# The turn of the routing scores behind nine parts of the shared network instead of two

## What was changed

The link with the mask keeps its place before part 1 but no longer has the turn of the scores behind it. Six empty links follow, and a link with the turn alone, so that the turn stands behind part 0 of the second block. Every later link, from the first count to the first gathers, moves by seven parts: the row numbers from part 5 of block 5 to part 4 of block 6.

```diff
-            links = [([("affinity", 1), ("rank", SEEN // 8)], []), ([("mask",)], [("score_turn",)])]
+            links = [([("affinity", 1), ("rank", SEEN // 8)], []), ([("mask",)], [])]
+            links += [([], [])] * 6 + [([], [("score_turn",)])]
             links += [([("count", i)], [("total", i)]) for i in range(len(BITS))]
             links += [([("final",)], [("final_total",)]), ([("choose",)], [("place",)]), ([("number",)], [("slots_turn",)]),
                       ([("slots",)], [])]
```

## What the kernel has to compute

```
shared_sum = vmap(_ffn)(flat_x, shared_w1, shared_w2).sum(0)
aff = sigmoid(flat_x @ gate_w + expert_bias)
_, topk_idx = top_k(aff, 2)
mask = (topk_idx[:, :, None] == arange(7)).any(axis=1)
score = where(mask, aff, -1.0).T
_, sel_idx = top_k(score, 585)
kept = take_along_axis(mask.T, sel_idx, axis=1)
w = where(kept, take_along_axis(aff.T, sel_idx, axis=1), 0.0)
out = vmap(_ffn)(flat_x[sel_idx], routed_w1, routed_w2)
routed_sum = zeros_like(flat_x).at[sel_idx].add(out * w[:, :, None])
```

## The kernel as it stood

| what | us |
|---|---|
| time, median of 3 (range) | 2166.25 (2163.31 to 2168.48) |
| the profiled execution's own time | 2170.76 |
| its span in the trace | 2169.0 |
| TensorE busy in the span | 1983.4 (91%) |
| VectorE busy | 1480.5 (68%) |
| ScalarE busy | 780.6 (36%) |
| GpSimd busy | 634.6 (29%) |

### Its profile

How to read it: one execution, slowest core, us unless ns; L and a number is a source line. 1 busy time by engine, 2 the same in 40 slices (tenths; PEclk the granted TensorE clock), 3 DMA queues, 4 the chain that set the end, 5 groups by cost and what they waited for, 6 DMA issues and landing times. The chain is left out here.

```text
span 2169.0 us, 35148 instructions
## 1 busy us (share of the span) xinstructions
PE 1983.4 (91%) x13798; PEld 1673.0 (77%) x13798; DVE 1480.5 (68%) x2847; ACT 780.6 (36%) x1548; POOL 634.6 (29%) x459
## 2 busy tenths in 40 slices
PE   5799999999999999799999999699999998988997
PEld 3477877877877878699999999477777777767886
DVE  5788888888888886455555555378866866784663
ACT  3544444444444443222222222345544443222332
POOL 1433333333333332000000000477655730002453
PEclk9699999999999999899999999799999986999999
DMA  4211111112112104132222221545433434325674
GB/s 123 84 49 60 59 59 61 67 60 74 63 60 67 61 31 137 49 107 98 98 98 98 98 98 40 200 147 161 143 124 123 131 127 138 117 78 175 149 178 68
DMA packets 111750, 214.64 MB, mean 99 GB/s; under 512 B 14242, under 2 KB 34786, under 8 KB 110562
## 3 DMA queue, kind: packets, MB, share of 16 engines
q1 hardware_dynamic: 104194, 195.30, 26.9%
q0 software_dynamic: 7392, 17.11, 3.9%
HBM read 136.11 MB, written 76.34 MB: 98 GB/s over the span
## 5 line engine op out<-in xcount | busy, mean ns | idle before, releaser
L1344 PE MATMUL psum<-kv,toep 128*128 128x288 f32 x1280 | 330.7, 421 | 43.4 <-ACT yx L1392 26.8
L1344 PEld LDWEIGHTS psum<-kv,toep 128*128 128x128 f32 x1280 | 250.8, 197 | 120.7 <-ACT yx L1392 32.4
L162 PE MATMUL psum<-xn_t_h,w_gate_h 128*128 128x256 f32 x768 | 232.8, 303 | 1.8 <-DVE x_all L316 1.8
L1011 POOL TENSOR_SCALAR_AFFINE_SELECT operands<-operands 128x512 f32<-128x512 f32 x128 | 94.6, 739 | 435.0 <-ACT operands L744 435.0
L164 PE MATMUL psum<-xn_t_h,w_gate_l 128*128 128x256 f32 x768 | 217.4, 283 | 0.0
L163 PE MATMUL psum<-xn_t_l,w_up_h 128*128 128x256 f32 x768 | 217.3, 283 | 0.0
L162 PE MATMUL psum<-xn_t_h,w_up_h 128*128 128x256 f32 x768 | 217.3, 283 | 0.0
L163 PE MATMUL psum<-xn_t_l,w_gate_h 128*128 128x256 f32 x768 | 217.3, 283 | 0.0
L164 PE MATMUL psum<-xn_t_h,w_up_l 128*128 128x256 f32 x768 | 216.6, 282 | 0.0
L269 ACT ACTIVATE th<-psum 128x256 f32<-128x256 f32 x192 | 73.8, 385 | 382.3 <-PE psum L164 382.3
L159 POOL TENSOR_TENSOR rstd<-rstd,minus_half 128x2 f32<-128x2 f32 x48 | 33.5, 699 | 576.6 <-DVE rstd L155 576.6
(11 more groups left out here) (300 smaller groups left out, 4852.4 us busy)
## 6 DMA issues: line engine op xcount, KB each, us to landing
toep<-ssm_padded_scratch SPq DMA_DIRECT2D x64, 256.0 KB, 3.5
kx<-in_ctx_pairs SPq DMA_DIRECT2D x32, 384.0 KB, 4.3
x_scratch<-x_all SPq DMA_DIRECT2D x21, 512.0 KB, 2.8
x_all<-in_x SPq DMA_DIRECT2D x16, 512.0 KB, 4.0
operands<-in_ctx_t SPq DMA_DIRECT2D x16, 512.0 KB, 4.7
xn_t_scratch<-xn_t_h SPq DMA_DIRECT2D x16, 512.0 KB, 2.7
xn_t_scratch<-xn_t_l SPq DMA_DIRECT2D x16, 512.0 KB, 3.6
xn_t_h<-xn_t_scratch SPq DMA_DIRECT2D x16, 512.0 KB, 3.6
```

The costliest lines, as they stand in the source:

```text
L162: pe.run.matmul(out, lhs[0], rhs[0], start=first, stop=False)
L1011: pool.run.affine_select(out=diag, in_=diag, compare_op=ALU.is_ge, fill=0.0, base=0, pattern=[[0, 2], [0, 2], [1, P]], channel_multiplier= ...
L1344: ins = pe.run.matmul(out, w[:, (o - k) * P:(o - k + 1) * P], pairs, start=(k == 0), stop=(k == o))
```

## A guess before measuring

TensorE was taken to set the time, its products gapless except where routing makes it wait. Idle time 7.55 us plus clock 1.2 us less 0.7 us gave 8.0 us off, so 2158.2 us, range 2154.5 to 2162.0.

## Timing with the edit

Run time stayed within half a per cent, down by 0.48%.

| what | before | after |
|---|---|---|
| time, median of 6 runs each, us | 2163.43 | 2153.48 |
| lowest to highest, us | 2160.99 to 2168.48 | 2151.32 to 2154.03 |
| ratio, 95% interval | | 0.9952 (0.9937 to 0.9966) |
| profiled execution, us | 2170.76 | 2153.64 |
| its span, us | 2169.0 | 2151.6 |

The change saves 9.95 us by the medians, 0.48%; the interval reaches from 0.34% to 0.63%, which is 7.4 to 13.6 us. The two spans differ by more, 17.4 us. Not all of that belongs to the change: the stage begins, with its first transposes, at 1796.72 us in the trace before and at 1790.83 us in the trace after, and the code up to there is the same.

What follows compares the result with a forecast made beforehand.

Steps and rivals of the forecast that it cites:

- All 7.55 us of idle time come off: TensorE ahead of the turn: seven more parts, at least 9.8 us, fill the gap and remove its whole 7.55 us.
- The scores are ready first: At the turn: VectorE finishes the scores before TensorE ends the seven added parts, at least 9.8 us, leaving no wait.
- The clock gives 1.2 us back: TensorE around the turn: without the pause the clock stays up, 1.5 us back less 0.3 us at half clock.
- The first count is 0.5 to 1 us late: Behind the second block's first products: VectorE, owing the first block's halves, finishes the count late; 0.7 us in the sum.
- The later waits keep their sum, give or take 2 us: Waits for one-hot tiles, 3.6 us, and counts, 2.1 us, move seven parts later with about the same sum.
- The gathers stay covered: Before the experts' transposes at 1977.62 us: row numbers shift to about 1955 us, still before gathers start at 1961.87 us.
- The way to slower: Near block 5's last sum: one-hot work delays store and gathers over 15 us; end about 2171 us, slower chance 0.03.

## Review

### Why the time fell, and where the forecast missed

**The cause.** Before the change TensorE ran two parts of the shared network (a part is six matmuls) and then waited to turn (transpose) the routing scores, which VectorE was still making. VectorE took 15.1 us for ranks, masks and scores in each of six traces, and the turn came 31.9 to 33.3 us after the stage's first transposes however many parts stood ahead of it. The change puts seven more parts of ready products, 9.8 us at full clock (42 matmuls, started from 1812.01 to 1821.54 us in the trace after), ahead of the wait, and the wait shrinks from 10.85 us to 1.12 us between a second trace of the kernel before and the trace after, whose heads ran alike (the head is the stretch of small matmuls and transposes ahead of the first product, 16.80 and 16.71 us). In the table the later steps are all of the routing behind the turn, from the first count of the threshold search on; times run from the stage's first transposes, the first sum is that of the block's second matrix, and the last column goes on to the transposes for the first expert:

| execution | turn after | first sum after | from there to the transposes |
|---|---|---|---|
| before, first trace | 33.2 | 47.7 | 133.2 |
| before, second trace | 32.1 | 47.3 | 134.7 |
| later steps alone moved by seven parts | 33.2 | 46.7 | 136.0 |
| turn behind five parts | 33.2 | 42.9 | 134.0 |
| after (turn behind nine parts) | 32.2 | 37.4 | 136.0 |

(us, each the difference of two starts in the timeline.) The turn hardly moves; what is done by then does. The first sum comes 9.8 to 10.3 us earlier, and 1.3 to 2.8 us go back behind it. With the later steps alone moved that last stretch is 136.0 us as well, so this cost seems to go with their place; one trace of each does not settle it. Moving the turn by three parts instead of seven gave 2161.06 us, by the ratio half of the gain; leaving the turn behind two parts and moving only the later steps gave a ratio of 1.000 (0.999 to 1.001). So the idle time ahead of the turn is shown to be the cause, and the place of the later steps is not.

**The forecast, point by point.** It said 2158.2 us, 8.0 us off, with a range of 2154.5 to 2162.0 us. Measured were 2153.48 us, 9.95 us off. The direction and the mechanism held. Of the 4.7 us between the two times 2.8 us lie in the base: the forecast started from 2166.25 us, the median of three runs, and over six the kernel before stood at 2163.43 us (2165.1 us over 29 later runs). The other 1.95 us are the saving, too small by a fifth going by the medians. The runs do not settle how much of that is real: 8.0 us is 0.37%, inside the measured interval of 0.34% to 0.63%.

- *All 7.55 us of idle time come off.* This is the step that failed, by its size. 7.55 us was what one execution showed, one whose head ran at half clock throughout. The kernel's second trace had 10.85 us, and in the trace pair with like heads 9.73 us came off (10.85 to 1.12), about the 9.8 us of work moved. "The scores are ready first" missed too: 1.12 us of waiting are left.
- *The clock gives 1.2 us back.* Behind the turn it did: where 3.08 us of the first trace before and 4.51 us of the second ran at 0.50, the granted clock is now 0.99. But 3.23 us at 0.50 now stand behind the new wait of 3.35 us. How much runs at half clock also differs between executions of one kernel: its head took 20.21 us at 0.50 and 16.80 us at 0.70 for the same instructions. The Trainium skill, in "TensorE: Matmul & The Clock Gate", Part 1, says that the number of matmuls run cold, at half clock, differs between runs of one kernel and should not be fitted. The two heads agree.
- *The first count is 0.5 to 1 us late.* It was 3.35 us late. The forecast named the reason, that VectorE owes the hidden rows of the first block, but took it to work these off while TensorE still had products. With nearly all of the wait for the scores filled, TensorE has one part left at that point, 1.4 us, and VectorE and ScalarE need 4.3 us in turns (1822.8 to 1827.1 us). With the count and the steps behind it one part later, the sums of the second matrix waited 2.39 us for the same operations, and the time was 2154.84 us, no better.
- *The later waits keep their sum, give or take 2 us.* Held: 4.1 us on the one-hot tiles, after 3.6 and 2.6 us in the two traces before, and 2.0 us for 2.1 us on the choice of ties.
- *The gathers stay covered.* Held: the first came 16.8 us ahead of the transposes, before 15.8 us.
- *The way to slower*, one-hot work and the split of weights delaying the gathers past the transposes, did not occur: with the later steps alone moved the time was that of before.

That the sum of 8.0 us comes near the saving is partly luck. From the first transposes to the experts' first product the stage took 189.05 us in the second trace before and 180.51 us in the trace after, 8.5 us less. It is made of other terms than the forecast's: the wait for the scores gave 2.2 us more than forecast, the first count took 2.65 us more (against the 0.7 us in the sum), and the two nearly cancel. All else gave 2.2 us, against the 1.2 us that the forecast put down to the clock. TensorE's busy time for the same 770 recorded matmuls fell by 2.6 us (164.11 to 161.52 us) at a mean granted clock of 0.94 instead of 0.91, and part of that is a draw: neither the first trace before nor the trace after has the 3.50 us at 0.51 that stand behind a later wait in the second trace before.

### What to carry to other kernels

When one engine waits for a result whose time another engine sets, filling the wait gains the ready work that can be put there, up to the length of the wait. That length in a single trace is only one draw: it grows by most of what the waiting engine saves ahead of it (here from 7.55 to 10.85 us with 4.5 us saved). Compare the time of the awaited result from a common start in two executions before sizing the gap, and take the base from more than a few runs. And look at what the setting engine owes the moment it is free, because the work moved ahead has outputs that it must still handle, and the next wait stands there.

### What the runs showed of the hardware

The clock granted to TensorE differed between executions of the same code by enough to change a stage. The 96 small matmuls and transposes ahead of the first product took 20.2 us at 0.50 in three of six traces (the kernel before, the later steps alone moved, the turn behind five parts) and 15.6 to 16.8 us at 0.70 to 0.72 in the other three. Of the 3.4 us between the two heads of the kernel before and the 1.05 us between their first two parts, 1.2 us reached the turn; the wait took up the rest (7.55 or 10.85 us).

A wait of the same length did not always cost the clock. The wait for the choice of ties was 2.07 us in the first trace of the kernel before, 2.06 us in the second and 2.04 us in the trace after. Behind the first and the last the matmuls went on at a granted clock of 1.00; behind the second 3.50 us ran at 0.51.

In the first trace of the kernel before, the first expert's transposes up to the next product took 10.16 us, and in the other traces 7.08 to 7.33 us. VectorE's last product of the shared network started 6.08 us after its operation before, though TensorE's matmuls for it had ended some 2.8 us earlier. What held it is open; it did not come again.
